# Projection of an attention block as three fp32r products, with normalisation and casts moved to ScalarE

## The edit

The weights and the turned activations are split into an upper fp32r part and a lower one, and each fp32 product becomes three fp32r products. VectorE splits the weights once and makes the lower part of the activations; ScalarE makes the upper part. Normalisation moves to ScalarE, as scale and bias; the bias `start` is made on GpSimd behind the root. Part 1 of pieces 0 and 1 is cast on ScalarE, two pieces later.

```diff
+        w_hi, w_lo = sb("w_hi", [P, ET, 3 * E], F32R), sb("w_lo", [P, ET, 3 * E], F32R)
-        xnT = [sb(f"xnT{k}", [P, ET, HALF]) for k in range(2)]
-        moments = [Moments(place, f"x{k}", NT) for k in range(2)]
+        xnT_hi = [sb(f"xnT_hi{k}", [P, ET, HALF], F32R) for k in range(2)]
+        xnT_lo = [sb(f"xnT_lo{k}", [P, ET, HALF], F32R) for k in range(2)]
+        moments = [Moments(place, f"x{k}", NT, -1) for k in range(2)]
...
                 def root(u, k):
                     pool.wait_ge(ve_ready, ONE + u + 1)
+                    if at_least(u, 2):
+                        pool.wait_ge(xn_ready, ONE + u - 1)
                     pool.tensor_tensor(rstd[k][:, :], moments[k].ve[:, :], minus_half[:, :], ALU.pow).then_inc(rstd_ready, 1)
+                    pool.wait_ge(rstd_ready, ONE + u + 1)
+                    pool.tensor_tensor(start[k][:, :], moments[k].mean[:, :], rstd[k][:, :], ALU.mult).then_inc(start_ready, 1)
...
                     for c in range(QKT):
                         if c == 1 and (is_unit(u + 2, UNITS)):
                             root(u + 2, k)
-                        pool.wait_ge(part1_ready, ONE + QKT * u + c + 1)
+                        pool.wait_ge(part1_ready[c // 2], ONE + 2 * u + c % 2 + 1)
                         pool.tensor_tensor(parts[k][c][:, 2, :], rest[c][:, :], parts[k][c][:, 1, :], ALU.subtract).then_inc(part2_ready, 1)
...
-                def normalise(u, j):     # VectorE
...
+                def low(u, k):           # VectorE
+                    dve.wait_ge(xnT_hi_ready, ONE + u + 1)
+                    for t in range(ET):
+                        ins = dve.tensor_tensor(xnT_lo[k][:, t, :], turned[t][:, :], xnT_hi[k][:, t, :].bitcast(F32), ALU.subtract)
+                    ins.then_inc(xnT_ready, 1)
...
                 dve.wait_ge(w_ready, ONE + 48)
+                dve.tensor_copy(w_hi[:, :, :], w[:, :, :]).then_inc(w_split, 1)
+                dve.wait_ge(w_split, ONE + 1)
+                dve.tensor_tensor(w_lo[:, :, :], w[:, :, :], w_hi[:, :, :].bitcast(F32), ALU.subtract).then_inc(w_split, 1)
+                low(0, 0)
...
                         dve.tensor_tensor(rest[c][:, :], qk[c][:, :], parts[k][c][:, 0, :], ALU.subtract).then_inc(rest_ready, 1)
-                        dve.wait_ge(rest_ready, ONE + QKT * u + c + 1)
-                        dve.tensor_copy(parts[k][c][:, 1, :], rest[c][:, :]).then_inc(part1_ready, 1)
-                        if more and c == 2:
-                            normalise(u + 2, j + 2)
+                        if c >= 2:
+                            dve.wait_ge(rest_ready, ONE + QKT * u + c + 1)
+                            dve.tensor_copy(parts[k][c][:, 1, :], rest[c][:, :]).then_inc(part1_ready[1], 1)
+                    if is_unit(u + 1, UNITS):
+                        low(u + 1, (j + 1) % 2)
...
+                def normalise(u, j):     # ScalarE
+                    k = j % 2
+                    act.wait_ge(start_ready, ONE + u + 1)
+                    if at_least(u, 2):
+                        act.wait_ge(turned_ready, ONE + u - 1)
+                    for t in range(NT):
+                        ins = act.activation(xn[k][:, t, :], xs[j % NBUF][:, t, :], ACT.Identity, bias=start[k][:, t:t + 1],
+                                             scale=rstd[k][:, t:t + 1])
+                    ins.then_inc(xn_ready, 1)
...
                         act.activation(parts[k][c][:, 0, :], qk[c][:, :], ACT.Copy).then_inc(part0_ready, 1)
+                        if c >= 2:
+                            act.wait_ge(rest_ready, ONE + QKT * u + c - 2 + 1)
+                            act.activation(parts[k][c - 2][:, 1, :], rest[c - 2][:, :], ACT.Copy).then_inc(part1_ready[0], 1)
+                        if c == 2 and is_unit(u + 2, UNITS):
+                            normalise(u + 2, j + 2)
                     if is_unit(u + 1, UNITS):
                         turned_away(u + 1, (j + 1) % 2)
...
+                PRODUCTS = (w_hi, xnT_hi), (w_hi, xnT_lo), (w_lo, xnT_hi)
...
                         for e in range(ET):
-                            ins = pe.matmul(qk_ps[c][:, :], w[:, e, c * P:(c + 1) * P], xnT[k][:, e, :],
-                                            start=(e == 0), stop=(e == ET - 1))
+                            for n, (of_w, of_x) in enumerate(PRODUCTS):
+                                ins = pe.matmul(qk_ps[c][:, :], of_w[:, e, c * P:(c + 1) * P], of_x[k][:, e, :],
+                                                start=(e == 0 and n == 0), stop=(e == ET - 1 and n == 2))
```

More of the change, by code:

```diff
@@ L216, in project_qkv @@
         xn = [sb(f"xn{k}", [P, NT, E]) for k in range(2)]
-        xnT = [sb(f"xnT{k}", [P, ET, HALF]) for k in range(2)]
-        moments = [Moments(place, f"x{k}", NT) for k in range(2)]
+        xnT_hi = [sb(f"xnT_hi{k}", [P, ET, HALF], F32R) for k in range(2)]
+        xnT_lo = [sb(f"xnT_lo{k}", [P, ET, HALF], F32R) for k in range(2)]
+        moments = [Moments(place, f"x{k}", NT, -1) for k in range(2)]
         rstd = [sb(f"rstd{k}", [P, NT]) for k in range(2)]
+        start = [sb(f"start{k}", [P, NT]) for k in range(2)]
         qk = [sb(f"qk{c}", [P, HALF]) for c in range(QKT)]
@@ L226, in project_qkv @@
         v_ps = [ps(f"v_ps{i}", [P, 2, E]) for i in range(2)]
-        w_ready = sem("w_ready")
+        w_ready, w_split = sem("w_ready"), sem("w_split")
         const_ready = sem("const_ready")
         x_ready = sems("x_ready", NBUF)
-        ve_ready, rstd_ready, xn_ready = sem("ve_ready"), sem("rstd_ready"), sem("xn_ready")
-        turned_ready, xnT_ready = sem("turned_ready"), sem("xnT_ready")
+        ve_ready, rstd_ready, start_ready, xn_ready = sem("ve_ready"), sem("rstd_ready"), sem("start_ready"), sem("xn_ready")
+        turned_ready, xnT_hi_ready, xnT_ready = sem("turned_ready"), sem("xnT_hi_ready"), sem("xnT_ready")
         qk_ps_ready, qk_ready = sem("qk_ps_ready"), sem("qk_ready")
-        part0_ready, rest_ready, part1_ready, part2_ready = (sem(f"{n}_ready") for n in ("part0", "rest", "part1", "part2"))
+        part0_ready, rest_ready, part2_ready = (sem(f"{n}_ready") for n in ("part0", "rest", "part2"))
+        part1_ready = sems("part1_ready", 2)
         parts_stored = sems("parts_stored", 2)
@@ L315, in statistics @@
                     if at_least(u, 2):
-                        dve.wait_ge(xn_ready, ONE + u - 1)
+                        dve.wait_ge(start_ready, ONE + u - 1)
                     moments[k].of(dve, step, [xs[j % NBUF][:, t, :] for t in range(NT)], E).then_inc(ve_ready, 1)
                     step.end()
-                def normalise(u, j):
[L322 to L330, removed]
+                def low(u, k):
[3 more added lines that the diff above has]
+                    ins.then_inc(xnT_ready, 1)
                 for j in range(2):
                     statistics(j, j, 0)
-                    normalise(j, j)
                 dve.wait_ge(w_ready, ONE + 48)
+                dve.tensor_copy(w_hi[:, :, :], w[:, :, :]).then_inc(w_split, 1)
+                dve.wait_ge(w_split, ONE + 1)
+                dve.tensor_tensor(w_lo[:, :, :], w[:, :, :], w_hi[:, :, :].bitcast(F32), ALU.subtract).then_inc(w_split, 1)
+                low(0, 0)
                 dve.wait_ge(const_ready, ONE + 3)
@@ L372, in turned_away @@
                     for t in range(ET):
-                        ins = act.activation(xnT[k][:, t, :], turned[t][:, :], ACT.Copy)
-                    ins.then_inc(xnT_ready, 1)
+                        ins = act.activation(xnT_hi[k][:, t, :], turned[t][:, :], ACT.Copy)
+                    ins.then_inc(xnT_hi_ready, 1)
+                def normalise(u, j):
[7 more added lines that the diff above has]
+                    ins.then_inc(xn_ready, 1)
+                for j in range(2):
+                    normalise(j, j)
                 turned_away(0, 0)
@@ L418, in _ @@
                 turn(0, 0)
-                pe.wait_ge(w_ready, ONE + 48)
+                pe.wait_ge(w_split, ONE + 2)
+                PRODUCTS = (w_hi, xnT_hi), (w_hi, xnT_lo), (w_lo, xnT_hi)
                 def body(u, j, i):
@@ L437, in body @@
                         for e in range(ET):
-                            ins = pe.matmul(v_ps[t // 2][:, t % 2, :], xnT[k][:, e, t * P:(t + 1) * P], w[:, e, 2 * E:3 * E],
-                                            start=(e == 0), stop=(e == ET - 1))
+                            for n, (of_w, of_x) in enumerate(PRODUCTS):
+                                ins = pe.matmul(v_ps[t // 2][:, t % 2, :], of_x[k][:, e, t * P:(t + 1) * P], of_w[:, e, 2 * E:3 * E],
+                                                start=(e == 0 and n == 0), stop=(e == ET - 1 and n == 2))
                         if t % 2:
```

## The computation

```python
# Q: (8, 1024, 256) fp32, W_packed: (256, 768)
qkv = _layernorm(Q) @ W_packed + b_packed
q, k, v = jnp.split(qkv, 3, axis=-1)
# attention with 16 heads of 16, causal softmax, output projection
x = Q + _layernorm(attention(q, k, v) @ W_out + b_out)
# soft mixture of 64 experts with 32 slots each
x = x + _layernorm(ffn(_layernorm(x), phi, W, b))
```

## Baseline

| | |
|---|---|
| profiled execution | 2897.06 us, span 2895.3 us |
| granted clock, mean | 0.969 |
| PE / DVE / ACT / POOL busy, whole span | 94% / 79% / 50% / 26% |
| 140 to 160 us: PE, DVE, ACT, POOL busy of 20 us | 20.00, 19.37, 10.49, 11.27 |
| 140 to 160 us: granted clock, DMA share, GB/s | 1.00, 1.00, 304 |
| start of the products of two units in a row | 142.57 and 153.76 us |
| normalising, DVE, 128x256, mean of one (four a unit) | 726 ns |
| copy of the turned rows out of PSUM, ACT, 128x512, mean of one (two a unit) | 584 ns |
| rest (subtraction), DVE, 128x512, mean of one | 693 ns |

### Profiler output for the unedited kernel

How to read it: one execution, slowest core, us unless ns; L and a number is a source line. 1 busy time by engine, 2 the same in 40 slices (tenths; PEclk the granted TensorE clock), 3 DMA queues, 4 the chain that set the end, 5 groups by cost and what they waited for, 6 DMA issues and landing times.

```text
span 2895.3 us, 51268 instructions
## 1 busy us (share of the span) xinstructions
PE 2716.2 (94%) x19008; PEld 1944.9 (67%) x19008; DVE 2287.8 (79%) x4926; ACT 1455.8 (50%) x2529; POOL 754.2 (26%) x854
## 2 busy tenths in 40 slices
PE   7979999999999998476999999999999998999998
PEld 4642333333333332255999999999999997999997
DVE  7988989889888884276888888888888884666664
ACT  4543677777777777254222222232222224666664
POOL 5540122222222121363322223322223320111111
PEclk9987999999999999787999999999999999999999
DMA  6983555565646460573434444444434446666663
GB/s 211 294 273 51 93 93 96 92 101 87 107 81 109 87 104 25 163 242 110 95 99 99 108 123 116 108 103 103 102 99 107 129 111 233 207 228 204 227 206 107
DMA packets 349746, 385.94 MB, mean 133 GB/s; under 512 B 18868, under 2 KB 299832, under 8 KB 339000
## 3 DMA queue, kind: packets, MB, share of 16 engines
q1 hardware_dynamic: 342328, 377.68, 50.5%
q10 hardware_dynamic: 7168, 4.98, 0.9%
HBM read 221.91 MB, written 159.91 MB: 132 GB/s over the span
## 4 chain that ended last, share of the span: by engine, by line
PE 50%; DVE 1%; issue 1%; POOL 0%; DMA 0%; ACT 0%; SPq 0%; DVEq 0%; POOLq 0%
PE disp_ring L1311 16%; PE disp_slots_ps L1324 15%; PE disp_slots_ps L1667 8%; PE disp_slots_ps L1669 4%; PE disp_ring L1338 4%; PE disp_slots_ps L1654 2%; PE disp_ring L1654 2%; DMA comb_y_raw<-y 0%; DVE disp_probs L1233 0%; DVE disp_batch_max L1227 0%; DVE disp_total L1244 0%; DVE disp_step_max L1235 0%; POOL comb_h L1553 0%; DVE disp_y_sb L1176 0%; DVE comb_y_both L1567 0%
## 5 line engine op out<-in xcount | busy, mean ns | idle before, releaser
L644 ACT ACTIVATE att_probs<-att_col_ps 128x512 f32<-128x512 f32 (+3 forms) x1536 | 657.5, 495 | 271.3 <-PE att_col_ps L781 262.0
L1311 PE MATMUL disp_ring<-moe_phi,moe_xfT 128*128 128x128 f32 x4096 | 483.6, 277 | 11.6 <-ACT disp_kept L1279 7.1
L1299 POOL TENSOR_TENSOR disp_probs<-disp_probs,disp_inverse 128x1024 f32<-128x1024 f32 x128 | 301.1, 2352 | 740.9 <-DVE disp_inverse L1249 740.9
L1284 ACT ACTIVATE disp_probs<-disp_probs 128x1024 f32<-128x1024 f32 x128 | 135.3, 1057 | 705.5 <-DVE disp_probs L1233 705.5
L1311 PEld LDWEIGHTS disp_ring<-moe_phi,moe_xfT 128*128 128x128 f32 x4096 | 472.7, 194 | 12.5 <-ACT disp_kept L1279 7.7
L1324 PE MATMUL disp_slots_ps<-disp_probs,moe_xf 128*128 128x128 f32 x4096 | 478.3, 275 | 2.7 <-POOL disp_probs L1299 2.7
L1324 PEld LDWEIGHTS disp_slots_ps<-disp_probs,moe_xf 128*128 128x128 f32 x4096 | 469.9, 192 | 4.7 <-POOL disp_probs L1299 3.1
L781 PE MATMUL att_col_ps<-heads_q,heads_k 99*128 99x512 bf16 (+3 forms) x1536 | 443.0, 333 | 16.5 <-ACT att_probs L644 14.0
L757 PE MATMUL att_row_ps<-heads_k,heads_q 96*128 96x512 bf16 (+3 forms) x1536 | 426.2, 336 | 31.8 <-PEq L67 13.9
L781 PEld LDWEIGHTS att_col_ps<-heads_q,heads_k 99*128 99x128 bf16 x1536 | 145.7, 97 | 385.0 <-ACT att_probs L644 157.8
L1667 PE MATMUL disp_slots_ps<-comb_y_both,comb_hi 128*128 128x512 f32 x1024 | 375.2, 407 | 9.1 <-DVE comb_lo L1592 4.6
(11 more groups left out here) (119 smaller groups left out, 3387.3 us busy)
## 6 DMA issues: line engine op xcount, KB each, us to landing
logits<-disp_kept SPq DMA_DIRECT2D x128, 512.0 KB, 5.2
comb_rows<-logits SPq DMA_DIRECT2D x64, 1024.0 KB, 5.4
parts<-qkv_parts SPq DMA_DIRECT2D x64, 384.0 KB, 4.0
heads_q<-parts SPq DMA_DIRECT2D x180, 128.0 KB, 5.1
heads_k<-parts SPq DMA_DIRECT2D x180, 128.0 KB, 7.7
v_ones<-qkv_v_ones SPq DMA_DIRECT2D x16, 1024.0 KB, 5.8
att_T<-att_o_sb SPq DMA_DIRECT2D x32, 512.0 KB, 3.2
disp_w_sb<-in_L_ffn_W_dram SPq DMA_DIRECT2D x16, 1024.0 KB, 7.1
```

What stands on the lines that cost most here:

```text
L644: ins = act.activation(probs[i][:, h, 0:width], col_ps[slot][:, 0:width], ACT.Exp, scale=float(HD) ** -0.5)
L1299: pool.tensor_tensor(probs[t % NPROB][:, :, :], probs[t % NPROB][:, :, :], inverse[t % 2][:, :].unsqueeze(1).to_broadcast([P, B, P]), ALU. ...
L1311: ins = pe.matmul(ring[slot][:, b, :], xfT[:, e, b * S + t * P:b * S + (t + 1) * P], phi_sb[:, e, bass.ds(c * P, P)], start=(e == 0), stop ...
```

## Timing with the edit

The edit cost 3.0% of the run time.

The changed kernel takes 2985.22 us (median of 6 runs, 2983.14 to 2988.51) beside 2900.12 us before (6 runs, 2892.43 to 2906.96): ratio 1.0296, 95% interval 1.0278 to 1.0313. It is 85.1 us slower. The profiled execution has a span of 2986.8 us.

What follows compares the result with a forecast made beforehand. A chain through ScalarE's wait for `start` was to set each projection unit's pace: 2901 + 66 (14 units) + 4 (weight split) + 20 (half clock), less a few us of relieved DMA, gave 2986 us, range 2955 to 3012.

Steps and rivals of the forecast that it cites:

- The 14 units at full clock: Projection loop: each unit takes 15.9 us instead of 11.19, adding 66 us over 14 units.
- the half clock: TensorE after its idle gaps: third piece some 1.9 us later, up to 27 us; three chances in four, 20 us counted.
- the start: Ahead of the projection's first product: splitting the weights adds about 4 us.
- relieved DMA: Whole kernel: less DMA pressure takes a few us off the forecast time.
- The step that failed at full clock: One projection unit: the chain through TensorE, ScalarE, GpSimd and VectorE lets the next unit start only after 15.9 us.
- the wait: ScalarE in each unit: stands still for GpSimd's subtraction (1.28), pow (1.37) and tiny product (about 0.2), about 3 us.
- the four normalisations: ScalarE in each unit, after the wait for `start`: estimated 0.4 us each, ending 11.2 us into the unit.
- TensorE's shorter work: Projection unit: three fp32r products, 24 passes of about 0.24 us, bring TensorE's unit to an estimated 9.4 us.
- The way to the other side: Projection: steps overlap across units, TensorE's shorter work sets the pace until DMA stops it, 2895 us; faster given 0.05.

## Afterwards

### Why the prediction was right

The forecast was 2986 us, slower, with a range of 2955 to 3012; measured are 2985.2 us. Direction and cause hold. Three terms of the sum were mis-sized, and they partly cancel, so that the total came within 1 us is in part luck. The 14 units at full clock were put at 66 us more, and took 63.2 us more with TensorE kept busy by further matmuls; the half clock was put at 20 us and made another 19.0 us of those units; the start was put at 4 us and made 7.8. A few us were taken off for relieved DMA, which no run shows: from 60 to 200 us of the kernel before, none of the engines' idle time was ended by a DMA.

**The main cause: ScalarE's ordered work, with a wait inside it, became the loop that sets the pace.** The forecast said that ScalarE would cast piece 0 late, that GpSimd makes `start` only behind that cast, and that ScalarE would stand still for about 3 us in each unit. It stands still for 2.70 to 2.78 us, as GpSimd's subtraction, root and product follow that cast (from 154.74 to 157.33 us in the unit that starts at 146.96). With `start` made one step earlier on GpSimd, and nothing else changed, the kernel took 2950.6 us: 34.6 of the 85.1 us are this wait. With the two extra copies off ScalarE as well it took 2927.8 us, 22.9 us less again; two copies of 0.61 us in 14 units explain 17 us of that, and a part of the rest is likely the clock. Wait and copies are two thirds of the loss.

The Trainium skill, "TensorE: Matmul & The Clock Gate", section "Architectural detail: the array is 16× 32×32, not 1× 128×128", says that the queues of ScalarE and VectorE are strict first-in-first-out. The trace agrees: TensorE was through with piece 3 about 154.1 us, and ScalarE, idle from 154.65 to 157.37, took it up only at 159.35, behind the normalisation.

**The unit was forecast at 15.9 us at full clock and measured at 17.0 to 17.9.** The step that failed at full clock is small: with TensorE kept busy a unit took 15.6 to 15.7 us. Inside it the wait was 0.3 to 0.4 us shorter than forecast, and the four normalisations longer, 2.07 us where 4 x 0.4 was taken. The Trainium skill, "ScalarE: Activation LUTs", section "What ACT_TABLE_LOAD costs", gives an ACTIVATE 186 ns and 0.833 ns per element, some 93 ns more for each scale or bias that is a per-partition operand, and an overlap of some 93 ns between neighbours. By these figures an estimate for one of 256 elements with both is 585 ns and for four in a row 2.06 us; the trace has a mean of 589 ns and 2.07 us.

**The half clock was forecast with the right sign and too large.** It was given three chances in four, at up to 1.9 us a unit. It did come, in every unit but the last: the first pass took about 0.79 us after gaps of 6 us. Kept away by idle-time matmuls it gave back 1.3 to 1.4 us a unit, 17.1 us by the start of attention, and 11.0 us of the kernel. From the fifth unit on it delays piece 0 alone: some 3.1 us into the unit the passes run at full speed again (3.5 to 4.8 us in the first four), and then TensorE delivers a piece in 1.4 us, which is ScalarE's own pace.

**The start of the stage was forecast 4 us later, for the split of the weights, and came 7.8 us later.** The split ended at 21.02 us. With the lower part of 1.29 us right behind it, the first product could have begun at about 22.4 us, an estimate, 4.6 us later than before. It came at 25.62. ScalarE had unit 1's normalisation, which waited for a second `start`, ahead of unit 0's copy; that copy began at 23.10 us where the old one began at 16.62. The step missed that the order which stalls the loop also stalls its start.

**TensorE's shorter work bought nothing.** A unit's products fit into about 9 us (106.62 to 115.83 us with TensorE kept busy), but VectorE was 97% busy too before the change (19.37 of 20 us), and the lower part of the activations lands on it. With normalisation and casts all on VectorE again, and the three products kept, the kernel still took 2939.3 us and a unit 14.12 us. So the products, with the split and the lower part, cost some 41 us by themselves in this order of work. Moving the normalisation to ScalarE was itself no loss: with the casts on VectorE in both, the kernel took 2927.8 us with the normalisation on ScalarE and `start` made early, and 2939.3 us with it on VectorE. The way to the other side, that the steps overlap and DMA becomes the limit, did not come: DMA fell from 304 to 188 GB/s.

With the wait and the copies gone from ScalarE the kernel is still 29 us slower than before. Attention then begins 28.2 us later: the first product comes 8.1 us later, 14 units of 12.90 instead of 11.32 us add 22.1 us, and 2 us come back at the end. How these 1.6 us a unit divide between the normalisation on ScalarE, the lower part on VectorE and the half clock was not separated.

### What to carry to other kernels

When work moves to an engine with idle time, write down that engine's order over one round and mark where each operation's input is made: here a root and a 0.2 us product on GpSimd, placed behind a subtraction that needed ScalarE's own late copy, cost 34.6 us. An engine at 59% of its time (11.87 of 20 us) can still set the pace if the next round's first operation is last in its queue. Shortening the work of the engine that seemed full gained nothing here, where a second engine was as full, and the gaps that followed lowered TensorE's clock.

### What the runs showed of the hardware

The granted clock fell for gaps shorter than the 4.59 us after which it was seen low before the change. With `start` made one step earlier, TensorE came back from gaps of 3.3 to 3.4 us to passes of 0.79 to 0.80 us (0.65 us once) in two units of three, and to 0.50 us in the third. With the casts moved back to VectorE as well, it could come back at full speed and slow down only then, as TensorE's timeline in that run shows after a gap of 2 us:

```profile
116.63 0.50 PE L453 MATMUL qkv_qk_ps<-qkv_xnT_hi,qkv_w_hi 128*128 128x512 f32 x1 [2.03 <-DVE qkv_xnT_lo L333]
...
117.20 0.40 PE L453 MATMUL qkv_qk_ps<-qkv_xnT_hi,qkv_w_lo 128*128 128x512 f32 x1
117.44 0.39 PE L453 MATMUL qkv_qk_ps<-qkv_xnT_hi,qkv_w_hi 128*128 128x512 f32 x1
...
118.31 0.63 PE L453 MATMUL qkv_qk_ps<-qkv_xnT_hi,qkv_w_hi 128*128 128x512 f32 x1
118.74 0.63 PE L453 MATMUL qkv_qk_ps<-qkv_xnT_lo,qkv_w_hi 128*128 128x512 f32 x1
...
121.55 0.39 PE L453 MATMUL qkv_qk_ps<-qkv_xnT_hi,qkv_w_lo 128*128 128x512 f32 x1
```

The passes start 0.23 us apart at first, 0.43 us apart from about 117.9 to 121.3, and 0.23 us apart again, with no idle time between them: the half clock met a busy engine a little over a microsecond after the gap.
